# A recurrent kernel whose VectorE loop gets a body of half the length and twice the passes

### What does this kernel compute?

```python
hs = _gru(hist, gru_W, gru_U, gru_b)                 # scan over T = 50
emb = jnp.concatenate([hs, news_b - hs, news_b, hs * news_b], axis=-1)
a = jax.nn.relu(jnp.einsum('bti,ij->btj', emb, att_W1) + att_b1)
a = jax.nn.relu(jnp.einsum('bti,ij->btj', a, att_W2) + att_b2)
ats = jax.nn.sigmoid(jnp.einsum('bti,ij->btj', a, att_W3) + att_b3)
...
def au_step(h, xs):
    xu_t, xr_t, xc_t, at_t = xs
    u = jax.nn.sigmoid(xu_t + h @ au_Uu)
    r = jax.nn.sigmoid(xr_t + h @ au_Ur)
    c = jnp.tanh(xc_t + r * (h @ au_Uc))
    u_ = at_t * u
    hn = (1.0 - u_) * h + u_ * c
    return (hn, None)
...
y = _sigmoid(x @ f_W + f_b)
```

### What does the change do?

VectorE's loop is stepped by `BLOCK` (8) and not by `HIST` (16), and its body has 8 slots. It covers the same slots 20 to 195, now in 22 passes with 21 back edges. The loops of TensorE, ScalarE and GpSimd are as they were. `slot` takes its buffers from `off` modulo 2, 4 or 8, so the operations and their order are the same.

```diff
@@ -1055,8 +1055,8 @@
                 early(s)
             for s in range(EARLY, LOOP_LO):
                 slot(s - s % NC, s % NC)
-            with dve.Fori(LOOP_LO, LOOP_HI, HIST) as s0:
-                for off in range(HIST):
+            with dve.Fori(LOOP_LO, LOOP_HI, BLOCK) as s0:
+                for off in range(BLOCK):
                     slot(s0, off)
             for s in range(LOOP_HI, ITEMS):
                 slot(s - s % NC, s % NC)
```

### What did one profiled run look like?

How to read it: one execution, slowest core, us unless ns; L and a number is a source line. 1 busy time by engine, 2 the same in 40 slices (tenths; PEclk the granted TensorE clock), 3 DMA queues, 4 the chain that set the end, 5 groups by cost and what they waited for, 6 DMA issues and landing times.

```text
span 1946.4 us, 29458 instructions
## 1 busy us (share of the span) xinstructions
PE 1923.2 (99%) x9206; PEld 849.3 (44%) x9206; DVE 1505.6 (77%) x2353; ACT 1447.0 (74%) x2445; POOL 1631.4 (84%) x1391
## 2 busy tenths in 40 slices
PE   8999999999999999999999999999999999999998
PEld 3444444444444444444444444444444444444443
DVE  6887777777777777777777777777777777777887
ACT  7877777777777777777777777777777777777765
POOL 6888888888888888888888888888888888888873
PEclk9999999999999999999999999999999999999999
DMA  3202102011011021110110110111101101101110
GB/s 123 88 22 75 70 31 71 27 70 71 27 70 71 27 74 66 34 71 27 71 71 27 71 71 27 71 66 35 72 27 70 71 27 70 71 27 71 55 44 1
DMA packets 37784, 108.61 MB, mean 56 GB/s; under 512 B 4348, under 2 KB 4732, under 8 KB 31304
## 3 DMA queue, kind: packets, MB, share of 16 engines
q1 hardware_dynamic: 37560, 107.57, 15.5%
q10 hardware_dynamic: 144, 0.26, 0.1%
HBM read 107.39 MB, written 0.42 MB: 55 GB/s over the span
## 4 chain that ended last, share of the span: by engine, by line
PE 85%; ACT 4%; issue 4%; DVE 3%; POOL 3%; DMA 0%; DVEq 0%; ACTq 0%; POOLq 0%
PE ps L1132 27%; PE ps L1134 27%; PE ps L1133 27%; PE ps L1211 3%; POOL x_lo L348 1%; PE ps L1202 1%; POOL hn L329 1%; ACT hn_hi L484 1%; DVE ps L813 1%; ACT a_hi L489 0%; POOL hn_lo L335 0%; DVE ps L831 0%; ACT x_hi L504 0%; POOL d L408 0%; POOL h_lo L341 0%
## 5 line engine op out<-in xcount | busy, mean ns | idle before, releaser
L1132 PE MATMUL ps<-h_hi,w_hi 128*128 128x512 f16 x1384 | 525.3, 380 | 6.7 <-DVE a_lo L819 1.8
L1133 PE MATMUL ps<-h_lo,w_hi 128*128 128x512 f16 x1384 | 524.5, 379 | 0.0
L1134 PE MATMUL ps<-h_hi,w_lo 128*128 128x512 f16 x1384 | 524.5, 379 | 0.0
L335 POOL TENSOR_TENSOR hn_lo<-hn,hn_hi 128x512 f16<-128x512 f32 x200 | 232.4, 1162 | 178.0 <-ACT hn_hi L484 177.9
L329 POOL TENSOR_TENSOR hn<-h,news 128x512 f32<-128x512 f32 x200 | 255.0, 1275 | 72.2 <-DVE h L1004 70.0
L630 ACT ACTIVATE ps<-gt,p_rest 128x512 f32<-128x512 f32 x181 | 125.0, 691 | 196.4 <-DVE gt L1001 196.4
L348 POOL TENSOR_TENSOR x_lo<-x,x_hi 128x512 f16<-128x512 f32 x196 | 227.2, 1159 | 21.5 <-ACT x_hi L504 17.0
L1132 PE MATMUL ps<-x_hi,w_hi 128*128 128x512 f16 x605 | 229.6, 379 | 5.8 <-ACT gu L645 5.0
L341 POOL TENSOR_TENSOR h_lo<-h,h_hi 128x512 f16<-128x512 f32 x200 | 232.6, 1163 | 0.7 <-ACT h_hi L479 0.7
L401 POOL TENSOR_TENSOR gus<-gu,score 128x512 f32<-128x512 f32 x182 | 231.8, 1273 | 0.0
L408 POOL TENSOR_TENSOR d<-h,hc 128x512 f32<-128x512 f32 x182 | 231.6, 1273 | 0.0
(11 more groups left out here) (145 smaller groups left out, 3748.0 us busy)
## 6 DMA issues: line engine op xcount, KB each, us to landing
score<-score_rows SPq DMA_DIRECT2D x50, 1024.0 KB, 5.2
x<-in_xs SPq DMA_DIRECT2D x199, 256.0 KB, 3.1
news<-in_xs SPq DMA_DIRECT2D x4, 256.0 KB, 5.0
p_rest<-in_pack_rest SPq DMA_DIRECT2D x1, 776.0 KB, 7.7
score_rows<-s_rows SPq DMA_DIRECT2D x25, 16.0 KB
p_att<-in_pack_att SPq DMA_DIRECT2D x1, 290.0 KB, 5.0
x<-in_xs ACTq DMA_DIRECT2D x1, 256.0 KB, 4.4
p_state<-in_pack_state SPq DMA_DIRECT2D x1, 192.0 KB, 4.9
```

The lines of the kernel that those rows point to most:

```text
L335: g.tensor_tensor(hn_lo[:, item % NC, :], hn[:, k, :], hn_hi[:, item % NC, :], ALU.subtract).then_inc(hnlo_ready, 1)
L1132: m.matmul(ps[:, bank, :], w_hi[:, w, :], hi, start=start, stop=False)
L1133: m.matmul(ps[:, bank, :], w_hi[:, w, :], lo, start=False, stop=False)
L1134: return m.matmul(ps[:, bank, :], w_lo[:, w, :], hi, start=False, stop=stop)
```

### How long did it take before?

| what | before |
|---|---|
| median of 3 runs | 1947.1 us |
| the profiled execution: its own time, its span | 1948.19 us, 1946.4 us |
| TensorE busy | 1923.2 us (99%) |
| GpSimd busy | 1631.4 us (84%) |
| VectorE busy | 1505.6 us (77%), 2353 instructions |
| ScalarE busy | 1447.0 us (74%) |
| granted TensorE clock | 1.0 in the whole span |
| instruction fetches, queue 14 | 65 packets, 0.53 MB |
| instruction fetches, queue 8 | 15 packets, 0.25 MB |

### What was predicted before the run?

TensorE was taken to bound the kernel, busy for 1923.2 of 1946.4 us. Saving 10 x 0.67 = 6.7 us, a little of it kept by other small waits, gave 1940.6 us, range 1938.8 to 1947.0 us.

### Did it help?

The edit saved 0.5% of the run time.

The changed kernel takes 1937.41 us (median of 5 runs, 1936.92 to 1937.68), the kernel before 1946.81 us in the same comparison (median of 5). The ratio is 0.995, with a 95% interval of 0.9936 to 0.9965: 9.4 us faster.

The account below looks back on a forecast made before the run.

Parts of the forecast that it names:

- the 10 idle stretches: VectorE ahead of line 813 at its 10 back edges: about 3.1 us each with nothing to wait for, 31.1 us in all.
- The loss for each back edge, 0.67 us: TensorE's line 1211 distances: 39.01 us over the back edge, less 37.79 and 0.55 us for score matmuls, gives 0.67 us.
- other small waits: Waits elsewhere in the kernel, said to keep a little of the 6.7 us saving.
- the five packets of a pass: VectorE's instruction fetches: three around a back edge, two in the rest, 8 KB each, some 40 KB, read as one body.
- The way to the slower side: VectorE's 8-slot body fetched again at every jump: 11 more stops of 0.67 us, 1954.5 us; slower by over 0.2%: chance 0.13.
- stops of half the length: At VectorE's back edges: if each stop were only half as long, VectorE's slack would swallow it and the time still fall.

### Why was the prediction right or wrong?

The main cause of the measured outcome: VectorE's loop body of 16 slots (307 instructions) did not stay resident, so that each of the 10 jumps back to its start waited about 3.1 us for code to be fetched, and each such stop cost TensorE 0.92 us. The body of 8 slots (161 instructions) stays, and its 21 jumps cost nothing that the trace shows. 10 x 0.92 = 9.2 us, of 9.4 us measured (1946.81 to 1937.41 us). Padding the body of 8 slots with no-operations to 307 instructions brought 21 stops and 1957.75 us; padded to 267 it took 1938.6 us.

- **That TensorE sets the time and that only its waits count: right.** VectorE's idle time fell by 31.1 us at its back edges, and the kernel by 9.4 us.
- **That the 10 idle stretches are fetches of a body that is too long, and that 8 slots would stay resident: right.** The profile after has no such stretch, and 50 of the 65 fetches of queue 14 are gone. With the body of 8 slots padded to 307 instructions the stops were back, and padded to 267 they were not, so it is the size and not the 16 slots that decides, at this place of the loop in the code.
- **The loss for each back edge, 0.67 us: too small, and this is the step that missed.** I took it from a single pass, the back edge near 443 us, as the excess of one distance of line 1211 over its neighbour less the score matmuls. That was the shortest stop of all: 2.88 us, where the other nine took 3.12 to 3.16 us. By the same reading at those nine the distance is 39.24 to 39.30 us against 38.33, so 0.91 to 0.97 us. With the mean of all ten, 0.92 us, the sum is 9.2 us and the time 1937.9 us, 0.5 us from the measured one; with 0.67 us it was 6.7 us and 1940.6 us. The range failed with the term: its lower end of 1938.8 us leaves room for 8.3 us, 0.83 us for each back edge, so that even 1937.9 us lies below it, and the measured 1937.41 us lay 1.4 us below it. The stops that were some 0.25 us longer than the shortest cost TensorE some 0.25 us more: in these ten, what a stop has beyond about 2.2 us (3.14 less 0.92) counts in full, so the smallest example is the worst one to take for all. The forecast also let other small waits keep a little of the gain, 0.2 us; nothing was kept.
- **That the five packets of a pass are one body, some 40 KB, and that 8 slots are 20 KB: wrong by two.** 65 packets are 0.53 MB, so five are 40 KB. But with a body of 88 slots, read straight on, VectorE fetched one packet of 8 KB for each 128 or so of its instructions (7 packets in 535 us), so 64 bytes each. The body of 307 is then about 20 KB and that of 161 about 10 KB. Each pass fetched twice what it ran. Three of the five packets come by reading straight on, about 52, 178 and 305 instructions into the body by the records of the trace, and two with the jump: the only jump of the 88-slot kernel had these two alone, and the last pass of the kernel before, which does not jump back, had the third of the others all the same. The likeliest reading is that fetching runs ahead, that with the third packet the start of the loop is pushed out just before the jump to it, and that the jump throws away what was read ahead. That the body of 267 ends ahead of the third packet and that of 307 just behind it fits this; moving the loop in the code was not tried. The error of two did no harm to the forecast, since it needed only that 8 slots are half of 16.
- **The way to the slower side, every one of the 21 jumps stopping: did not come, and would have been dearer than I said.** I put 11 more stops at 7.4 us. With the body of 8 slots padded to 307 instructions it was made to happen: 19.15 us more than padded to 267, 0.91 us for each jump, and 11.04 us more than the kernel before (1957.75 against 1946.71 us). That stops of half the length would have cost nothing fits the 2.2 us above; no run had such stops.

The Trainium skill, "Runtime: NRT & Kernel Launch", section "Instruction fetch mechanics", says that fetching goes ahead in order only and that a taken branch whose target is outside the pages now held forces a fetch before execution goes on. The traces agree: a stop of about 3.1 us and two packets that only the jump brings at each back edge of a body of 307 instructions, none at 161 or 267, and none of this kind within a body of 1603 read straight on. The same section gives room for 512 instructions on an engine such as VectorE. By size alone a body of 307 would stay, and it did not. The packets agree with 512 if what is read ahead takes room too: five packets of 128 instructions in a pass of 307 are 640, and by the same count a pass of 267 would need four, 512. This is an estimate from the page's figure and the packets, and no run tested it.

### What carries over to other kernels?

A loop body that one engine cannot keep resident shows itself as idle time by "issue" ahead of the body's first operation, as often as there are back edges, with packets on an instruction queue beside it. On VectorE here 267 instructions stayed and 307 did not, with the loop at the same place in the code; at another place the limit may be another. So count the instructions of each engine's body, look in the trace for the stops, and shorten only the body of the engine that has them. Here twice as many jumps cost nothing, and a body so long that it jumps once cost 1.0 us. When you price such a stop, take the loss at every occurrence in the trace and not at one.

### What did the runs show of the hardware that I had not expected?

- The edge is sharp. Between 267 and 307 instructions in VectorE's body the cost of a back edge went from nothing visible to a stop of 3.1 us. Where in between it lies was not tried; a packet of instructions is fetched about 305 instructions into the body, and the body that reaches it is the one that stops. Whether the place of the body in the code moves the edge was not tried either.
- A jump back to resident code left no gap between two operations of VectorE: 0.62 us from start to start over the back edge, and 0.60 us between the two operations before it.
- No-operations sent to VectorE were free here: 106 in each of 22 passes, 2332 in all, left TensorE's distance from its first to its last line 1211 matmul at 1823.6 us, since VectorE is not the engine that sets the time. VectorE's busy time rose by 12.2 us, and the median by 1.2 us, which the profile shows ahead of those matmuls and not in the loop.
